# Sort: the multiplication by tile numbers moved from Pool to VectorE

## The diff under test

Pool's part of the sort is gone. VectorE does the multiplication, as the third instruction of each step, after a wait for its own first comparison. Pool's clearing of the slot rows now waits for the last product of probabilities and values of the attention stage (in the second sort; in the first that wait has the value 0 and is left out).

```diff
-            def sort(r):
-
-                def numbers(i, w):
-                    step_ = HOTS * i + w
-                    wait_apart(pool, inv_slot, r * STEPS + step_ + 1)
-                    g.tensor_tensor(slot_num[:, w, 1, :, :], slot_hot[:, w, :, :],
-                                    tile_no[:, bass.ds(INV * step_, INV)].unsqueeze(1).to_broadcast([P, SLOTS, INV]),
-                                    ALU.mult).then_inc(inv_tile, 1)
-
-                for i in range(0, STEPS // HOTS):
-                    for w in range(HOTS):
-                        numbers(i, w)
-
             def ffn(r):
...
                 pool.wait_ge(weights_lo, 1)
+                wait(pool, pv_done, 4 * BATCH * r)
                 step(g.memset(slot_rows[:, :, :], 0.0))
...
             router()
-            sort(0)
             ffn(0)
             ones_of_values()
             attention()
-            sort(1)
             ffn(1)
...
                         v_.tensor_tensor(hot_[:, w, :, :], iota[:, 0:width, :],
                                          where_[:, bass.ds(INV * step_, INV)].unsqueeze(1).to_broadcast(
                                              [P, width, INV]), ALU.is_equal).then_inc(ready, 1)
+                    dve.wait_ge(inv_slot, r * STEPS + step_ + 1)
+                    v_.tensor_tensor(slot_num[:, w, 1, :, :], slot_hot[:, w, :, :],
+                                     tile_no[:, INV * step_:INV * (step_ + 1)].unsqueeze(1).to_broadcast(
+                                         [P, SLOTS, INV]), ALU.mult).then_inc(inv_tile, 1)
```

## What the kernel has to compute

```python
x = x + 0.5 * ffn(layernorm(x))       # x: (32, 256, 128) = 8192 tokens
x = x + attention(layernorm(x))
x = x + 0.5 * ffn(layernorm(x))

def ffn(x):                            # for each token
    macro = sigmoid(x @ macro_w)       # 4 groups, the best one is kept
    micro = sigmoid(x @ micro_w)       # 2 experts in each group, both are kept
    w = normalized(macro) * normalized(micro)
    out = sum over the 2 experts of w * ((silu(x @ gate_w) * (x @ up_w)) @ down_w)
```

## Where the time went without the edit

| what | value |
|---|---|
| median of 3 runs | 1117.71 us |
| the profiled execution, its own time | 1117.81 us |
| its span | 1116.0 us |
| busy PE / VectorE / ScalarE / Pool | 925.1 / 789.0 / 551.2 / 602.0 us |
| Pool, multiplication by tile numbers (L583) | 32 times, 749 to 758 ns |
| VectorE, comparison of slots (L1061, 128x272) | 32 times, median 731 ns, least 299 ns |
| VectorE, comparison of places (L1061, 128x512) | 32 times, median 412 ns |
| ScalarE, multiplication by partition numbers (L743) | 0.52 us |
| Pool, clearing of the slot rows (L612), second sort | 1.47 us, from 886.73 us |
| VectorE, two operations of L1073 beside that clearing | 0.61 us for both, from 886.87 us |

### Its profile

How to read it: one execution, slowest core, us unless ns; L and a number is a source line. 1 busy time by engine, 2 the same in 40 slices (tenths; PEclk the granted TensorE clock), 3 DMA queues, 4 the chain that set the end, 5 groups by cost and what they waited for, 6 DMA issues and landing times.

```text
span 1116.0 us, 25900 instructions
## 1 busy us (share of the span) xinstructions
PE 925.1 (83%) x7836; PEld 693.4 (62%) x7836; DVE 789.0 (71%) x3880; ACT 551.2 (49%) x1348; POOL 602.0 (54%) x746
## 2 busy tenths in 40 slices
PE   7736999999936888988888888888884399999996
PEld 7724888888713555665565655556552278888884
DVE  5595666666656788888888888888875855556553
ACT  5432334333312577776676767676672333333332
POOL 4045666666431566665655555665331566666662
PEclk9999999999955999999999999999996589999998
DMA  9074111111085334434443333344300611111110
GB/s 276 1 156 107 43 43 47 46 42 45 23 206 134 98 92 111 117 103 114 111 106 106 98 102 98 93 112 109 94 3 0 158 42 43 42 43 46 44 40 15
DMA packets 77995, 92.40 MB, mean 83 GB/s; under 512 B 9412, under 2 KB 68492, under 8 KB 72616
## 3 DMA queue, kind: packets, MB, share of 16 engines
q1 hardware_dynamic: 69160, 73.62, 25.4%
q0 software_dynamic: 8704, 17.13, 5.6%
HBM read 58.88 MB, written 30.22 MB: 80 GB/s over the span
## 4 chain that ended last, share of the span: by engine, by line
PE 54%; DVE 23%; ACT 9%; DMA 6%; issue 5%; POOL 1%; SPq 1%; POOLq 0%; ACTq 0%; DVEq 0%
PE bank L1413 11%; DVE bank L1180 10%; PE bank L1367 6%; PE bank L1369 6%; PE bank L1368 5%; PE bank L1378 5%; ACT prob L854 4%; DMA q_stack<-negmaxT 4%; PE bank L1437 3%; DVE k_stack L1061 3%; PE bank L1499 2%; DVE maxs L1180 2%; PE bank L1318 2%; PE bank L1483 2%; PE bank L1442 2%
## 5 line engine op out<-in xcount | busy, mean ns | idle before, releaser
L1180 DVE CUSTOM_DVE_ANT_0 bank<-bank,mask_qk 128x256 f32<-128x256 f32 (+1 forms) x1024 | 331.4, 392 | 83.9 <-PE bank L1462 78.9
L655 POOL TENSOR_SCALAR_AFFINE_SELECT prob<-prob 128x512 f32<-128x512 f32 x256 | 158.6, 635 | 205.4 <-ACT prob L854 205.0
L854 ACT ACTIVATE prob<-bank 128x512 f32<-128x512 f32 x384 | 219.4, 606 | 44.7 <-PE bank L1478 28.9
L1146 DVE SCALAR_TENSOR_TENSOR ffn_space<-ffn_space,prob,bank 128x256 f32<-128x256 f32 x272 | 118.6, 478 | 146.0 <-ACT ffn_space L763 142.9
L759 ACT COPY ffn_space<-bank 128x256 f32<-128x256 f32 x272 | 88.0, 376 | 251.1 <-PE bank L1378 251.1
L599 POOL DMA_INDIRECT prob<-token_rows,ids x136 | 140.0, 1030 | 48.0 <-issue 44.3
L1413 PE MATMUL bank<-down_s,ffn_space 128*128 x1088 | 153.7, 285 | 1.3 <-ACT ffn_space L759 1.3
L1413 PEld LDWEIGHTS bank<-down_s,ffn_space 128*128 128x128 f32 x1088 | 131.9, 191 | 24.2 <-issue 22.0
L1180 DVE DVE_READ_ACCUMULATOR2_ANT maxs<- 128x1 f32 x1024 | 146.0, 143 | 0.0
L1478 PE MATMUL bank<-q_stack,k_stack 98*128 98x256 bf16 x512 | 100.1, 278 | 13.3 <-DMA q_stack<-negmaxT 12.5
L1462 PE MATMUL bank<-k_stack,q_stack 96*128 96x256 bf16 x512 | 98.0, 285 | 11.7 <-DMA k_stack<-qk_parts 9.3
(11 more groups left out here) (179 smaller groups left out, 1850.2 us busy)
## 6 DMA issues: line engine op xcount, KB each, us to landing
q_stack<-qk_parts SPq DMA_DIRECT2D x32, 576.0 KB
k_stack<-qk_parts SPq DMA_DIRECT2D x96, 192.0 KB
qk_parts<-ffn_space SPq DMA_DIRECT2D x64, 192.0 KB, 2.3
token_rows<-rows SPq DMA_DIRECT2D x16, 528.0 KB, 8.8
rows<-x SPq DMA_DIRECT2D x8, 520.0 KB, 7.2
rows<-in_x SPq DMA_DIRECT2D x8, 512.0 KB, 7.1
prob<-token_rows,ids POOLq DMA_INDIRECT x136, 2.6
x<-norm_space,ids POOLq DMA_INDIRECT x68, 2.3
```

The costliest lines, as they stand in the source:

```text
L655: g.affine_select(out=some, in_=some, compare_op=ALU.is_ge, fill=0.0, base=0, pattern=[[0, 4], [1, P]], channel_multiplier=-1).then_inc(pr ...
L854: s_.activation(dst, src[:, :], ACT.Exp).then_inc(st_free, 1)
L1146: ins = v_.scalar_tensor_tensor(hid[:, w, h], silu[:, w, h], slot_rows[:, u, W0 + e:W0 + e + 1], UP[w][:, h], ALU.mult, ALU.mult)
L1180: ins = v_.tensor_tensor_reduce(src[:, j * keys:(j + 1) * keys], src[:, j * keys:(j + 1) * keys], mask_qk[:, 0:keys], 1.0, LEAST, ALU.add, ...
```

## Measured

Faster: a run takes 0.71% less time than it did.

The changed kernel took 1110.56 us, the median of 6 runs (1106.55 to 1111.85), against 1118.64 us for the kernel before, run beside it (6 runs, 1116.94 to 1124.07). The ratio is 0.9929, with a 95% interval of 0.9902 to 0.9955: 8.1 us faster.

A forecast was written before the change was run, and what follows sets the result against it. The two inversions lie on the path in full, paced by VectorE held up by Pool. Saving 4.2 us a sort, 8.4 us for both, less 0.3 us for the clearing: 1117.7 - 8.1 = 1109.6 us, range 1107.3 to 1112.3 us.

The forecast's parts named there:

- the 4.2 us foreseen: Each sort, first comparison of slots to the bank's reading: 17.6 us today, 13.4 us predicted, so 4.2 us less.
- The two inversions: Two inversions of 16 steps each: no feed-forward work can start there, so their length is on the path in full.
- Pool's work holds VectorE up: In each step Pool's multiplication holds VectorE's comparison of slots, 0.74 us against 0.21 us with Pool idle; removing it returns that.
- The multiplication costs VectorE 0.21 us: In each step VectorE's added multiplication, of the comparison's form (128x272, bf16), costs about 0.21 us; a step becomes 0.76 us.
- The rival of the prediction: VectorE's multiplication takes 0.73 us, a step 1.28 us, the kernel about 1127 us; chance of slower 0.03.
- TensorE (0.66 us for a step's matmuls) and ScalarE (0.52 us): In each step TensorE's four matmuls (0.66 us) and ScalarE's multiplication (0.52 us) both stay below the 0.76 us step.
- The end of a sort: After 16 steps (12.2 us), four small operations and the last matmuls take some 1.2 us; bank read at 13.4 us.
- The 0.3 us taken back for Pool's clearing: Pool's 1.47 us clearing now falls on other VectorE work, between attention and sort and in first routing: 0.3 us lost.
- the sum is 8.4 us: Predicted saving of both sorts together, 4.2 us each, before the 0.3 us for Pool's clearing is taken back.

## Looking back

### Why the prediction was right

Forecast were 1109.6 us and a gain of 8.1 us; measured were 1110.56 us and 8.1 us, at a ratio of 0.9929 (0.9902 to 0.9955). The interval allows gains of 5.0 to 11.0 us, so that the two gains agree to 0.1 us is luck; what supports the forecast is that each sort was shorter by the 4.2 us foreseen. The main cause of the gain is that VectorE no longer stands still beside Pool. In a step of the sort VectorE compares numbers of slots and of places, and in the kernel before Pool multiplied the first result by the number of the tile. That multiplication ran beside VectorE's next comparison of slots and stretched it from 0.29 to 0.73 us, in all but the first of the 16 steps of each sort; the move removed that 0.44 us and put 0.21 us of multiplication in its place, so that a step went from 0.99 to 0.76 us. The run that shows it kept the multiplication on VectorE and let Pool multiply constants beside it, with nobody waiting: 0.73 us for the held instruction again, 1.20 us for a step, 1125.85 us for the kernel.

Step by step:

- The two inversions (the 16 steps of each sort and what follows up to the reading of the result) lie in full on the path. Right: each was shorter by 4.2 us from its first comparison to the first reading of the result (17.6 to 13.4 us), and the following stage passed that on. Behind the second sort the first fetch of rows started 4.2 us earlier, counted from the sort's first comparison. Behind the first sort the first fetch started only 3.9 us earlier, but the second fetch started 4.25 us earlier.
- Pool's work holds VectorE up. Right, and shown by the run just told. The Trainium skill, "SBUF — State Buffer", section "Who interferes with whom", states that a VectorE instruction with two inputs in SBUF (the memory on the chip that the engines work from) contends with a GpSimd (Pool) instruction that reads SBUF, and that the ports they share are an exclusive lock, where the order of issue decides who blocks. The trace agrees: the held instruction ends 0.15 to 0.16 us after Pool's in the steps read (Pool's multiplication ended at 871.95 us and the comparison beside it at 872.11 us in the kernel before).
- The multiplication costs VectorE 0.21 us, by its likeness to the comparison of the same size. Right: 0.21 us between its start and the next one, and with a second one in each step the step grew from 0.76 to 0.97 us. The rival of the prediction, a multiplication of 0.73 us by its form or its wait, did not come: that length was seen only with Pool at work beside it.
- TensorE (0.66 us for a step's matmuls) and ScalarE (0.52 us) don't become the limit at 0.76 us. Right, by a small margin: TensorE's weight load idled 0.37 us in each step, but its matmuls only 0.10 us.
- The end of a sort takes some 1.2 us after the last step, with the result read at 13.4 us. Right: 13.38 us, both times. Of the 4.2 us saved, 3.65 us came from the multiplication (a run with the clearing put back had sorts of 13.92 us) and 0.54 us from the clearing's new place.
- The 0.3 us taken back for Pool's clearing, because it would now fall on other work of VectorE. This term was mis-sized: the profiles show nothing of it. In the first routing the clearing (1.42 us from 51.93 us) stood beside operations of VectorE that took 0.95 and 0.42 us with it and without it, and the first comparison of the first sort began at 67.30 us after and 67.32 us before; in the attention (1.42 us from 836.82 us) it fell, but for its last 0.17 us, into a time in which VectorE waited for TensorE. Without the term the sum is 8.4 us, which lies within the measured interval just as well, and the medians can't tell the two apart.

### What to carry to other kernels

An instruction that takes 0.73 us at one place and 0.29 us at another of the same form is most likely being held, and the row of the neighbour that ends just ahead of it is the first suspect (0.15 us ahead here); a run that lets the suspect work with nobody waiting for it tells. Where VectorE is the pace of a stage, work given to Pool may not be free even when nobody waits for it: compare what it holds VectorE up (0.44 us here) with what the work costs on VectorE itself (0.21 us). And when a stage gets shorter, look for the transfer that ran in its shadow, but follow the delay one step further before you book it as a loss. Here the writes of the token rows came to end last and let the first fetch start 0.28 us late, yet that fetch ended 1.1 us after a long operation of VectorE's, as before, and nothing was lost. A further cut of the first sort would meet this limit: by an estimate from these rows, of a fetch that can't start before 82.9 us and takes 1.0 us alone but ended at 84.96 us, about 1 us more can be had until the writes have to start or end earlier.

### What the runs showed of the hardware that was not expected

Which operation is held depends on both sides. Pool's clearing (a memset of 1.42 to 1.47 us) stretched a tensor-scalar operation of VectorE from 0.20 to 0.72 us in the kernel before, and to 0.74 us in the run with the clearing put back; the two scalar-tensor-tensor operations beside the same clearing took 0.61 us with it and 0.61 us without it. Where the clearing and a tensor-scalar operation began within 0.02 us of each other (in the kernel with Pool multiplying constants), the latter took 1.45 us instead of 0.25 us, as long as the clearing of 1.42 us. Pool's multiplication held both kinds that stood beside it, the two-input comparison (0.73 us) and the tensor-scalar operation (0.63 against 0.25 us). The same section of the Trainium skill's "SBUF — State Buffer" draws this line: an instruction with two SBUF inputs contends only with a GpSimd instruction that reads SBUF, and a memset only writes it, while tensor_scalar can enter a mode that takes the shared ports too, and in that mode contends with GpSimd. The trace agrees on who was held and who was not; in which mode the tensor-scalar operations ran, no run shows.

Pool waits too. Its multiplication ended 0.50 us after VectorE's comparison of places in the changed kernel with Pool beside (876.29 to 876.79 us and 877.49 to 877.99 us) and in the kernel before (871.45 to 871.95 us), whether it had begun 0.25 or 0.19 us ahead of that end. So of the 0.75 us that the profile gives Pool's instruction, some 0.25 us is most likely a wait for VectorE. That is argued from the alignment; no run timed Pool's instruction alone.

A fetch that Pool issues is stretched as well. The first fetch behind the first sort took 2.07 to 2.42 us in the six profiles, and in each it ended 1.10 to 1.13 us after an operation of VectorE of 2.28 us that stood beside it (the one that writes `up_lo`, the low half of a weight), however long after that operation's start it had begun (0.99 to 1.31 us); the fetches that followed took 1.0 us, and the first fetch behind the second sort, with no such operation beside it, took 1.1 us. That VectorE's operation holds Pool's fetch is the likely reading; no run took the operation away.
